# Contraction of the soft expert layer split as 128 + 64 rows, experts taken in pairs

## The edit

The 192 contracted rows become 128 + 64, and the 64-row parts of two halves lie on partitions 0 to 63 and 64 to 127: of the two halves of `phi`'s columns in the logits, of the two experts of a pair in the first layer. For this `xt` gets its last 64 rows twice (one more matmul per tile), and the slot inputs go to `slots_a` (128 rows) and `slots_b` (64 rows of two experts), so that an image has three products to copy instead of four. The class share is stored in a second order too and spread twice. Weights come as pair blocks, two loads of 1,152 KB each per pair, in a ring of four pairs; three first-layer and two second-layer blocks are loaded early. The loops over the experts are unrolled.

```diff
@@ class Phi, clear (called by GpSimd in stage_tok ahead of the gathers)
+        pool.memset(self.halves[:, :], 0.0).then_inc(self.halves_r, 1)
+        for c in range(2):
+            pool.memset(self.halves[c * SB:(c + 1) * SB, c:c + 1], 1.0).then_inc(self.halves_r, 1)
@@ soft_dispatch
+                    sp.dma_start(cls_rows[b:b + 1, 1, :].rearrange("o (u e s) -> o e u s", u=2, s=SL),
+                                 row.rearrange("o (e u s) -> o e u s", u=2, s=SL)).then_inc(dwc_out, 16)
...
                 sp.dma_start(dwb[:, :, :], bass.AP(tensor=cls_rows.tensor, offset=0,
-                                                   ap=[[0, DK], [ES, B], [1, ES]])).then_inc(dwb_in, 16)
-                sp.wait_ge(dwb_in, 16)
+                                                   ap=[[0, P], [2 * ES, B], [1, ES]])).then_inc(dwb_in, 16)
+                for u in range(2):
+                    sp.dma_start(dwb2[u * SB:(u + 1) * SB, :, :], ...).then_inc(dwb_in, 16)
+                sp.wait_ge(dwb_in, 48)
@@ turn_x
-                    for c in range(DC):
-                        mm = pe.transpose(ps[0:DK, bank, at:at + P], k.xn[:, t, c * DK:(c + 1) * DK], k.ident[:, :])
+                    pe.transpose(ps[:, bank, 0:P], k.xn[:, t, 0:SA], k.ident[:, :])
+                    pe.transpose(ps[0:SB, bank, P:2 * P], k.xn[:, t, SA:D], k.ident[:, :])
+                    pe.matmul(ps[SB:P, bank, P:2 * P], k.xn[:, t, SA:D], k.ident[:, :], start=True, stop=True)
@@ logits
-                    for c in range(2):
-                        for d in range(DC):
-                            mm = pe.matmul(ps[:, 2 * (n % 2) + c, :], k.xt[:, d, t * P:(t + 1) * P],
-                                           k.phi[:, d, c * 512:(c + 1) * 512], start=d == 0, stop=d == DC - 1)
+                    for c in range(2):
+                        pe.matmul(ps[:, 2 * (n % 2) + c, :], k.xt[:, 0, t * P:(t + 1) * P],
+                                  k.phi[:, c * HES:(c + 1) * HES], start=True, stop=False)
+                    for c in range(2):
+                        half = slice(c * SB, (c + 1) * SB)
+                        mm = pe.matmul(ps[:, 2 * (n % 2) + c, :], k.xt[half, 1, t * P:(t + 1) * P],
+                                       k.phi[half, ES:ES + HES], start=False, stop=True)
@@ slot_inputs
-                        mm = pe.matmul(ps[0:DK, 6 + m % 2, :], k.xn[:, 2 * b + j, d * DK:(d + 1) * DK],
-                                       dw[:, (2 * b + j) % DWR, c * 512:(c + 1) * 512], ...)
+                        if u < 2:
+                            mm = pe.matmul(ps[:, 6 + m % 2, :], k.xn[:, 2 * b + j, 0:SA], row[:, u * HES:(u + 1) * HES], ...)
+                        else:
+                            for q in range(2):
+                                mm = pe.matmul(ps[q * SB:(q + 1) * SB, 6 + m % 2, :].rearrange("p (e s) -> p e s", s=SL),
+                                               k.xn[:, 2 * b + j, SA:D],
+                                               row.rearrange("p (e u s) -> p u e s", u=2, s=SL)[:, q, :, :], ...)
@@ soft_experts, loads
-                with sp.Fori(1, EC) as i:
-                    for r in range(R):
-                        sp.wait_ge(l2, (i - 1) * R + r + 1)
-                        sp.dma_start(k.w1[r][:, :, :], a["sw1"][ds(i * R + r, 1)]).then_inc(k.s_w[r], 16)
-                        sp.dma_start(k.w2[r][:, :, :], a["sw2"][ds(i * R + r, 1)]).then_inc(k.s_w[r], 16)
+                load2(2)
+                load(3)
+                load2(3)
...
+                for p in range(PRING, PAIR_N):
+                    sp.wait_ge(l1, 4 * (p - PRING) + 4)
+                    load(p)
+                    sp.wait_ge(l2, 2 * (p - PRING) + 2)
+                    load2(p)
@@ soft_experts, first layer
-                    for j in range(HJ):
-                        for d in range(DC):
-                            mm = pe.matmul(ps[:, 2 * (r % 2) + j // 3, (j % 3) * P:(j % 3 + 1) * P],
-                                           k.w1[r][:, d, j * P:(j + 1) * P], rhs, ...)
+                    for q in range(2):
+                        for j in range(HJ):
+                            if p >= 1 and j == 4:
+                                pe.wait_ge(gelu45, 2 * (p - 1) + q + 1)
+                            pe.matmul(hidden(p, q, j), w[:, q * HID + j * P:q * HID + (j + 1) * P],
+                                      slots_a[:, 2 * p + q, :], start=j % 4 == 0, stop=False)
+                    for j in (4, 5, 0, 1, 2, 3):
+                        for q in range(2):
+                            half = slice(q * SB, (q + 1) * SB)
+                            mm = pe.matmul(hidden(p, q, j), w[half, 2 * HID + j * P:2 * HID + (j + 1) * P],
+                                           slots_b[half, p, :], start=False, stop=j in (3, 5))
@@ soft_experts, order
-                with pe.Fori(0, EC - 1) as i:
-                    for r in range(R):
-                        layer1(i + (r + 1) // R, (r + 1) % R)
-                        layer2(i, r)
+                for p in range(PAIR_N):
+                    if p + 1 < PAIR_N:
+                        layer1(p + 1)
+                    layer2(p)
```

More of the change, by code:

```diff
@@ L989 @@
 L2_TINY = 1e-24
+SA, SB = P, D - P
+HES = ES // 2
+PAIR_N = EX // 2
+W1N = 3 * HID
+W2N = 2 * HJ * D
+EARLY1 = 3
+EARLY2 = 2
+PRING = 4
 def alloc_soft(k, a, st):
-    k.phi = k.sb("phi", [DK, DC, ES], F32, st)
-    k.w1 = [k.sb(f"soft_w1_{r}", [DK, DC, HID], F32, st) for r in range(R)]
-    k.w2 = [k.sb(f"soft_w2_{r}", [P, HJ, D], F32, st) for r in range(R)]
+    k.phi = k.sb("phi", [P, ES + HES], F32, st)
+    k.pair_w1 = [k.sb(f"soft_pair_w1_{r}", [P, W1N], F32, st) for r in range(EARLY1)]
+    k.pair_w2 = [k.sb(f"soft_pair_w2_{r}", [P, W2N], F32, st) for r in range(EARLY2)]
     k.b1 = k.sb("soft_b1", [P, EX, HJ], F32, st)
@@ L1000, in alloc_soft @@
     k.s_phi_unit = k.sem("soft_phi_unit")
-    k.s_w = [k.sem(f"soft_w_loaded{r}") for r in range(R)]
+    k.s_w1 = [k.sem(f"soft_w1_loaded{r}") for r in range(PRING)]
+    k.s_w2 = [k.sem(f"soft_w2_loaded{r}") for r in range(PRING)]
     k.s_soft = k.sem("soft_small_loaded")
     k.preload += [(k.b1[:, :, :], a["sb1"], k.s_soft)]
-    for r in range(R):
-        k.preload_late += [(k.w1[r][:, :, :], a["sw1"][r], k.s_w[r]), (k.w2[r][:, :, :], a["sw2"][r], k.s_w[r])]
+    for r in range(EARLY1):
+        k.preload_late += [(k.pair_w1[r][:, :], a["spair1"][r], k.s_w1[r])]
+    for r in range(EARLY2):
+        k.preload_late += [(k.pair_w2[r][:, :], a["spair2"][r], k.s_w2[r])]
 class Phi:
@@ L1012, in __init__ @@
         self.k, self.a = k, a
-        self.sq = sb("phi_squares", [DK, DC, ES])
+        self.sq = sb("phi_squares", [P, ES + HES])
+        self.halves = sb("phi_halves", [P, 2])
         self.ss = sb("phi_ss", [P, EC])
@@ L1036, in column_sums @@
         pe.wait_ge(k.s_ones, 1)
-        pe.wait_ge(self.sq_r, DC)
+        pe.wait_ge(self.sq_r, 1)
+        pe.wait_ge(self.halves_r, 3)
         for e in range(EC):
-            for d in range(DC):
-                mm = pe.matmul(k.ps[:, bank, e:e + 1], self.sq[:, d, e * P:(e + 1) * P], k.ones[0:DK, 0:1],
-                               start=d == 0, stop=d == DC - 1)
+            pe.matmul(k.ps[:, bank, e:e + 1], self.sq[:, e * P:(e + 1) * P], k.ones[:, 0:1], start=e == 0, stop=False)
+        for e in range(EC // 2):
+            mm = pe.matmul(k.ps[:, bank, e:e + 5:4], self.sq[:, ES + e * P:ES + (e + 1) * P], self.halves[:, :],
+                           start=False, stop=e == EC // 2 - 1)
         mm.then_inc(self.ss_m, 1)
@@ L1069, in spread @@
         for c in range(2):
-            mm = pe.matmul(k.ps[0:DK, bank + c, :], k.ones[:, 0:DK],
+            mm = pe.matmul(k.ps[:, bank + c, :], k.ones[:, :],
                            self.diag[:, 4 * c:4 * c + 4, :].rearrange("p e q -> p (e q)"), start=True, stop=True)
@@ L1076, in copy_factor @@
         for c in range(2):
-            act.activation(self.wide[:, c * 512:(c + 1) * 512], self.k.ps[0:DK, bank + c, :],
+            act.activation(self.wide[:, c * 512:(c + 1) * 512], self.k.ps[:, bank + c, :],
                            ACT.Copy).then_inc(self.wide_r, 1)
 def scale_phi(k, pool):
-    for d in range(DC):
-        pool.tensor_tensor(k.phi[:, d, :], k.phi[:, d, :], k.phi_factor[:, :], ALU.mult).then_inc(k.s_phi_unit, 1)
+    pool.tensor_tensor(k.phi[:, 0:ES], k.phi[:, 0:ES], k.phi_factor[:, :], ALU.mult).then_inc(k.s_phi_unit, 1)
+    for c in range(2):
+        half = slice(c * SB, (c + 1) * SB)
+        pool.wait_ge(k.s_phi_unit, c + 1)
+        pool.tensor_tensor(k.phi[half, ES:ES + HES], k.phi[half, ES:ES + HES],
+                           k.phi_factor[half, c * HES:(c + 1) * HES], ALU.mult).then_inc(k.s_phi_unit, 1)
+    pool.wait_ge(k.s_phi_unit, 3)
 def stage_soft(k, a):
@@ L1101, in soft_dispatch @@
     EXR = 3
-    cls_rows = nc.dram_tensor("dispatch_cls", (B, ES), F32, kind="Internal").ap()
```

(154 more changed lines are left out.)

39 lines of the change are left out of this document (18 added, 21 removed).

## The program it belongs to

```python
B, L, D = (4, 256, 192); E, S, H = (32, 32, 768)
xn = _l2norm(x, axis=2)                       # the class tokens are 4 more rows
phin = scale * _l2norm(phi, axis=0)
logits = jnp.einsum('bld,des->bles', xn, phin)
d_w = jax.nn.softmax(logits, axis=-1)
c_w = jax.nn.softmax(logits.reshape(b, l, E * S), axis=-1)
slots = jnp.einsum('bld,bles->besd', xn, d_w)
h = gelu(jnp.einsum('besd,edh->besh', slots, w1) + b1[:, None, :])
eo = jnp.einsum('besh,ehd->besd', h, w2) + b2[:, None, :]
return jnp.einsum('bkd,blk->bld', eo.reshape(b, E * S, d), c_w)
```

## Where the time went without the edit

| | |
|---|---|
| runs | 776.09 us median (772.12 to 788.38) |
| profiled execution: own time, span | 770.56 us, 768.9 us |
| TensorE busy | 677.2 us (88%) |
| first layer, L1383 | 768 records, 90.9 us busy |
| second layer, L1394 | 384 records, 67.5 us busy |
| logits, L1180 (96 rows, 512 columns) | 72 records, 32.1 us busy |
| slot inputs, L1203 (96 output rows, 512 columns) | 64 records, 28.6 us busy |
| loads of expert weights | 64 of 576 KB |
| spread of the class share | one load of 1,536 KB, 8.8 us to landing |

### One profiled run, no edit

How to read it: one execution, slowest core, us unless ns; L and a number is a source line. 1 busy time by engine, 2 the same in 40 slices (tenths; PEclk the granted TensorE clock), 3 DMA queues, 4 the chain that set the end, 5 groups by cost and what they waited for, 6 DMA issues and landing times. The chain is left out here.

```text
span 768.9 us, 12026 instructions
## 1 busy us (share of the span) xinstructions
PE 677.2 (88%) x4388; PEld 486.3 (63%) x4398; DVE 279.8 (36%) x608; ACT 223.1 (29%) x507; POOL 146.0 (19%) x206
## 2 busy tenths in 40 slices
PE   3067799999999989989999999998988999889995
PEld 3035495445455454436999999988454566479983
DVE  0000324555655538982333222254542215111210
ACT  1022322443433423333444444400340013122211
POOL 6662120011010103331000000001008202401114
PEclk9999899999999999999999999998988999989999
DMA  8306200000000001102888888600616790435513
GB/s 204 117 3 184 66 0 1 1 1 2 1 1 1 1 1 42 42 0 42 244 253 250 261 254 259 199 1 27 248 52 174 294 357 1 143 115 177 170 56 89
DMA packets 31032, 83.30 MB, mean 108 GB/s; under 512 B 7826, under 2 KB 19054, under 8 KB 29778
## 3 DMA queue, kind: packets, MB, share of 16 engines
q1 hardware_dynamic: 28034, 78.94, 33.2%
q0 software_dynamic: 2960, 3.84, 2.0%
HBM read 77.14 MB, written 5.63 MB: 108 GB/s over the span
## 5 line engine op out<-in xcount | busy, mean ns | idle before, releaser
L1383 PE MATMUL banks<-slots,soft_w 96*128 (+1 forms) x768 | 90.9, 275 | 1.1 <-PEq L1136 1.1
L1383 PEld LDWEIGHTS banks<-slots,soft_w 96*128 96x128 f32 x768 | 89.8, 192 | 1.9 <-issue 1.9
L1447 DVE TENSOR_TENSOR eo<-banks,b_rows 32x192 f32 x128 | 45.3, 354 | 105.2 <-PE banks L1394 102.2
L1432 ACT ACTIVATE hid<-banks,soft_b 128x128 f32<-128x128 f32 x192 | 55.5, 368 | 61.4 <-PE banks L1383 61.3
L1394 PE MATMUL banks<-soft_w,hid 128*128 128x192 f32 x384 | 67.5, 326 | 0.0
L868 DVE TENSOR_REDUCE nm<-banks 128x2 f32<-128x906 f32 x48 | 53.0, 1103 | 39.6 <-PE banks L665 39.6
L832 ACT ACTIVATE pt<-banks 128x1024 f32<-128x1024 f32 (+1 forms) x48 | 49.0, 1023 | 58.5 <-PE banks L691 58.5
L1394 PEld LDWEIGHTS banks<-soft_w,hid 128*128 128x128 f32 x384 | 61.7, 190 | 0.0
L665 PE MATMUL banks<-kt,qt 32*128 32x453 f32 x192 | 49.4, 590 | 6.2 <-DVE nm L868 3.8
L84 PE MATMUL banks<-dense 128*128 128x512 bf16 x148 | 42.4, 428 | 11.9 <-PEq L2468 10.2
L691 PE MATMUL banks<-qa,kt 32*128 32x256 f32 (+1 forms) x384 | 51.5, 386 | 0.0
(11 more groups left out here) (285 smaller groups left out, 972.6 us busy)
## 6 DMA issues: line engine op xcount, KB each, us to landing
soft_w<-in_sw SPq DMA_DIRECT2D x64, 576.0 KB, 5.3
hy_band<-in_hband SPq DMA_DIRECT2D x6, 1540.0 KB, 6.8
route_tile_wi<-in_wi SPq DMA_DIRECT2D x15, 576.0 KB
switch_wo<-in_wo SPq DMA_DIRECT2D x1, 4608.0 KB, 16.2
hy_x_spread<-x_rows SPq DMA_DIRECT2D x24, 128.5 KB, 5.6
vt<-in_vt SPq DMA_DIRECT2D x1, 2496.0 KB
dwc_spread<-dispatch_cls SPq DMA_DIRECT2D x1, 1536.0 KB, 8.8
sorted_x<-route_zeros SPq DMA_DIRECT2D x16, 96.0 KB, 1.7
```

What stands on the lines that cost most here:

```text
L1383: mm = pe.matmul(ps[:, 2 * (r % 2) + j // 3, (j % 3) * P:(j % 3 + 1) * P], k.w1[r][:, d, j * P:(j + 1) * P], rhs, start=d == 0, stop=d == ...
L1432: ins = act.activation(hid[:, r % 2, j, :], ps[:, 2 * (r % 2) + j // 3, (j % 3) * P:(j % 3 + 1) * P], ACT.Gelu, bias=k.b1[:, ds(i * R + r, ...
L1447: dve.tensor_tensor(eo[SL * r:SL * (r + 1), b, ds(i, 1), :].rearrange("p e d -> p (e d)"), ps[SL * b:SL * (b + 1), 4 + r, 0:D], b2[SL * r: ...
```

## Timing with the edit

Run time went up by 1.5%.

| | before | after |
|---|---|---|
| median (10 runs each) | 775.57 us (769.16 to 788.38) | 786.26 us (782.17 to 793.88) |
| ratio, 95% interval | | 1.0147 (1.010 to 1.0195) |
| profiled execution: own time, span | 770.56, 768.9 us | 787.19, 785.5 us |

The account below looks back on a forecast made before the run. TensorE's own work was taken to bound the experts. 776.09 us less 15 (experts) and 4 (dispatch) gave 757, and about 1 less for shorter copies gave 756 us, range 743 to 768 us.

Parts of the forecast that it names:

- the price of everything outside the soft layer: Outside the experts and dispatch: only GpSimd's extra memsets and the third turning matmul were priced, below 1 us.
- The experts: Expert stretch, first layer: 0.37 to 0.53 us less per expert, 12 to 17 us over 32, taken as 15 us.
- the last stage's rows: Last stage's profile: 12 full records take 1.43 us, 12 alternating 64-row records 0.87 us; used to price the first layer.
- The loads: Expert weights: 31.8 MB at 259 GB/s take 123 us, less than the experts' new 133 us, so they can follow.
- The dispatch: Logits and slot inputs lose some 12 us of TensorE, class share's spread comes about 7 us later; net 4 us gained.
- The rival named for the slower side: Experts gain nothing, the spread stalls the dispatch by 12 us, unrolled code starves TensorE: 792 us; slower by over 2%: 0.06.
- 15, 4 and 1: Gains in us: 15 in the experts, 4 net in the dispatch, about 1 from shorter copies at the dispatch's end.

Follow-up runs that it names:

- the last two experiments: The kernel before with GpSimd's second gather row waiting for y2t, 777.77 us; the changed kernel with that wait and the class share from a constant, 758.87 us.

## Afterwards

### Why the prediction was wrong

The kernel became slower because its tokenizer lost 18 us, not because of the experts. The attention began at 108.6 instead of 90.8 us: in the tokenizer GpSimd issues 26 gathers, waits for the column sums of `phi` (the squares summed for its norms, a product of TensorE), and issues 16 more. Before, the sums came so late that GpSimd issued no gather for 7.2 us, and TensorE's held-back results reached ScalarE in that gap. In the changed kernel the sums came at 21.0 instead of 40.9 us and GpSimd ran on; the product that the whole tokenizer waits for came through only behind the last gather, and what ScalarE makes of it began at 64.1 instead of 45.9 us. With one wait put back that makes GpSimd stand still, the changed kernel took 763.8 instead of 786.3 us and its attention began at 88.0 us; in the old kernel the attention began at 108.2 us when that pause was taken away and at 107.8 us when half of the sums was left out.

Why the sums came earlier is shown less well. By the records they ended at 15.0 instead of 18.8 us: they began 2.2 us earlier and were 24 records instead of 32. In all four traces where they ended by 15.3 us ScalarE had them at 15.9 to 21.0 us; with the old 32 records it had them at 25.8, 32.7 and 40.9 us, and only the last leaves a pause behind gathers that are out at 36 to 37 us. So the kernel before had its pause by luck, and the loss of the change is as large as that luck: in two later sets of runs, on two chips, the old kernel, untraced, took 775.5 to 796.7 and 791.4 to 799.9 us.

- The step that failed was the price of everything outside the soft layer: the sum had no term for the tokenizer but the sentence that the extra memsets and the third turning matmul cost below 1 us. It went by the length of the instructions and left out their order: the column sums of `phi` lie in the first stage, and a result that came earlier let GpSimd's gathers run on earlier. The true cost was 17.9 us there. The memsets themselves took 0.34 us. The third turning matmul made the tiles 0.73 instead of 0.25 us long, 3.9 us for eight, of which VectorE's wait for the logits shows 3.2.
- The experts: forecast 15 us less, 13.9 measured (150.2 to 136.3 us). 64-row records alternating between two row groups started every 0.064 us, full ones every 0.115 us, so an expert took 4.16 us instead of 4.63, inside the 4.10 to 4.26 that follow from the last stage's rows. The Trainium skill, "TensorE: Matmul & The Clock Gate", section "Part 3: Packing small matmuls — row/col tiling", says that matmuls on different row groups run side by side; the trace agrees, with 1.8 times the rate for two groups, though no run here has the same records on one group alone.
- The loads: forecast not to bind; right, 270 GB/s at a share of 0.72.
- The dispatch: forecast 4 us less, measured 5.2 more. VectorE's wait for the class share grew from 0.3 to 9.5 us where 7 more was forecast: the spread itself, once issued, came 6.0 us later, near its price, but the eight stores ahead of it, four before, took 3.1 us more, which had no term. In the changed kernel with the wait of the tokenizer put back, taking the share from a constant and leaving out its stores shortened the dispatch by 9.1 us, from 81.0 to 71.9, so the wait lies on the path. The rest of the dispatch, the longer turning included, thus saved 4.3 us (76.2 to 71.9), where a net gain of 4 with 7 for the share had counted on 11. In the middle of the stage VectorE took a tile every 6.2 us instead of 7.7.
- The rival named for the slower side had no overlap in the experts, a stalled dispatch and starved code. Only the stall came, 9.1 us instead of 12; that its sum of 792 us lies near the measured 786 is luck. No rival spoke of the first stage.

With the wait in both, the changed kernel took 763.8 and the old one 777.8 us (two chips). In their traces dispatch and experts together took 217.6 and 226.6 us, so the soft layer's part of the change was worth about 9 us, where 20 was forecast (15, 4 and 1); another 5 lay in the tokenizer.

What is open: what in the chip holds TensorE's results back. The runs show when they come, not why; and not why results inside the second row of gathers came promptly in the kernel before, once the pause had let the earlier ones through.

### What to carry to other kernels

Read every stage that a diff touches, not only the one that it is about: a shorter instruction list can hand an in-order engine its next work earlier, and what that work then holds up may cost more than the change gains. Where an idle gap before a long row of gathers lets other engines' results through, make the gap by a wait of its own rather than by the accident of a late result. When a second copy of an operand is made for packing, price the copy and its wait in the stage that makes it (here 9.1 us for the wait and up to 3.9 for the copy).

### What the runs showed of the hardware

- While GpSimd issued indirect gathers back to back (one every 1.25 us), TensorE's results reached ScalarE up to 36 us after their records ended: 36 us with the shortened sums (26.6 to 63.05), 24.7 us in the changed kernel. In these seven traces the last of them came 4.4 to 7.1 us after the issue of a row's last gather had ended, if GpSimd stood still that long; a gap of 2.4 us did not help. From 40 to 60 us of the changed kernel, inside such a wait, the DMA engines were busy for only 0.09 of the time. In the kernel before, results inside the second row came within 0.2 us.
- The time at which the unchanged 32-record sums came varied between 25.8, 32.7 and 40.9 us in three executions of the old program's order, though the records end at 18 to 19 us; sums that ended at 14.8 to 15.3 us came at 15.9 to 21.0 in four executions. The kernel before was 775.6 us in one set of runs and 796.1 on the chip of the last two experiments; the wait took it to 777.8 there.
